# Second pass of a fused layer: a PSUM-held factor, totals in delta's banks, shifts moved to ScalarE, its order turned, one GpSimd wait

**Profile.** The page is one execution under the profiler, slowest core; times in us unless marked ns, Lnnn a source line. Parts: engine busy times, 40 slices in busy tenths (PEclk is TensorE's granted clock), DMA queues, the critical chain, the costliest instruction groups (busy, mean ns, idle before and its releaser), DMA issues.

```text
span 3463.7 us, 42418 instructions; the slowest of 8 cores (3444.0 to 3463.7 us)
## 1 busy us (share of the span) xinstructions
PE 3149.8 (91%) x14094; PEld 1393.7 (40%) x14378; DVE 1822.0 (53%) x2293; ACT 1060.6 (31%) x1452; POOL 1253.1 (36%) x897
## 2 busy tenths in 40 slices
PE   6898888888888866799999999999999999999997
PEld 2343333333333322344444444444444444444443
DVE  4448999999999822132333333333323345655653
ACT  4444555555666522211111111111111111111211
POOL 0235777777777701000110111111111144444443
PEclk9999999999999988899999999999999999999999
DMA  8963555444444379555554566656666576565554
GB/s 212 244 200 76 122 123 127 111 110 110 110 109 101 71 129 190 116 116 116 115 127 102 146 157 168 153 135 156 155 159 156 145 160 144 143 145 137 140 134 107
DMA packets 672583, 474.17 MB, mean 137 GB/s; under 512 B 584154, under 2 KB 584410, under 8 KB 672368
## 3 DMA queue, kind: packets, MB, share of 16 engines
q1 hardware_dynamic: 605168, 246.18, 35.1%
q0 software_dynamic: 67200, 225.26, 23.3%
HBM read 234.66 MB, written 109.05 MB: 99 GB/s over the span
## 4 chain that ended last, share of the span: by engine, by line
PE 65%; DVE 17%; issue 9%; DMA 3%; SPq 3%; ACT 2%; DVEq 1%; POOL 1%; ACTq 0%; POOLq 0%
PE PS L590 25%; PE PV L605 25%; PE EP L304 6%; DVE mv L808 4%; SPq L1371 3%; DVE x L771 2%; PE G L340 2%; DVE g L763 2%; DVE Cs L787 2%; PE Mq L574 2%; DVE x L747 2%; DVE dl L803 1%; DMA xqT<-sc_xn 1%; DVE bst L639 1%; DVE bst L640 1%
## 5 line engine op out<-in xcount | busy, mean ns | idle before, releaser
L590 PE MATMUL PS<-KT,qT 128*128 128x512 bf16 x4015 | 904.1, 380 | 13.3 <-ACT P L1113 8.9
L605 PE MATMUL PV<-V,PT 128*128 128x512 bf16 x4015 | 899.9, 379 | 4.3
L590 PEld LDWEIGHTS PS<-KT,qT 128*128 128x128 bf16 x4096 | 402.0, 98 | 495.7 <-issue 15.8
L869 DVE TENSOR_REDUCE mxs<-PS 128x1 f32<-128x1024 f32 x256 | 313.5, 1225 | 535.5 <-PE PS L590 535.5
L605 PEld LDWEIGHTS PV<-V,PT 128*128 128x128 bf16 x4096 | 400.5, 98 | 483.6
L1261 POOL DMA_DIRECT2D sc_z<-zs x96 | 51.8, 539 | 1179.3 <-PE PS L590 1116.0
L1113 ACT ACTIVATE P<-PS,nb 128x2048 bf16<-128x2048 f32 x128 | 250.0, 1953 | 372.8 <-DVE nb L882 372.6
L1108 ACT ACTIVATE al<-nb,nb 128x1 f32<-128x1 f32 x96 | 28.3, 295 | 893.9 <-DVE nb L885 893.9
L498 PE MATMUL PY<-WrT,xnT 128*128 128x512 bf16 x1002 | 269.9, 427 | 25.9 <-DVE x L771 23.7
L1175 POOL TENSOR_TENSOR ea<-dl,A_bc 128x1024 f32<-128x1024 f32 x64 | 174.1, 2721 | 256.1 <-ACT dl L1031 218.0
L304 PE MATMUL PF<-W_eff,xn2T 128*128 128x512 bf16 x1002 | 230.0, 379 | 1.2
(11 more groups left out here) (161 smaller groups left out, 3523.6 us busy)
## 6 DMA issues: line engine op xcount, KB each, us to landing
xr<-x SPq DMA_DIRECT2D x128, 512.0 KB, 4.0
sc_z<-zs POOLq DMA_DIRECT2D x96, 512.0 KB, 4.7
zl<-sc_z POOLq DMA_DIRECT2D x96, 512.0 KB, 5.9
qT<-sc_qT POOLq DMA_DIRECT2D x128, 256.0 KB, 5.0
sc_x<-x SPq DMA_DIRECT2D x64, 256.0 KB, 3.1
sc_xn<-xn3b SPq DMA_DIRECT2D x64, 256.0 KB, 2.1
V<-sc_xn POOLq DMA_DIRECT2D x64, 256.0 KB, 7.9
x2l<-sc_x POOLq DMA_DIRECT2D x32, 512.0 KB, 5.5
```

What stands on the lines that cost most here:

```text
L590: ins = t.matmul(PS[:, b * 512:(b + 1) * 512], qT[m % 3][:, c, :], KT[r % 2][:, c, b * 512:(b + 1) * 512], start=(c == 0), stop=(c == 7))
L605: ins = t.matmul(PV[:, h * 512:(h + 1) * 512], PT[n % 2][:, j, :], V[r % 2][:, j, h * 512:(h + 1) * 512], start=(j == 0), stop=(j == 15))
L869: v.reduce_max(mxs[:, m % 4, h:h + 1], PS[:, h * 1024:(h + 1) * 1024], AX).then_inc(mx_v, 1)
```

**Timings so far.**

| of the kernel before | value |
|---|---|
| time of the profiled execution; span of its slowest core | 3465.6 us; 3463.7 us |
| busy share of that span: PE, DVE, ACT, POOL | 91%, 53%, 31%, 36% |
| share of the chain that ended last: PE, DVE | 65%, 17% |
| busy us in 570 to 900 us: PE, DVE, ACT, POOL (of 330) | 277.9, 318.2, 198.5, 242.5 |
| VectorE's u1b, Cs, dl, x1 (L780, L787, L803, L771), mean | 1226, 1221, 1225, 1210 ns |
| GpSimd's four operations (L1175, L1181, L1187, L1192), mean | 2748, 3332, 2359, 2346 ns |
| TensorE's wait ahead of the totals (L484) for g, 570 to 900 us | 42.8 us in 22 waits |
| busy us in 1300 to 3464 us: PE (of 2164) | 2077.8 |

**Task.**

```python
def _layernorm(x, axis=-1, eps=1e-5): ...
def attn_a(x, ...):                      # x: (4, 8192, 1024)
    proj = x @ W_proj.T
    delta, Bs, Cs, residual = jnp.split(proj, 4, axis=-1)
    delta = softplus(delta @ W_delta.T + b_delta)
    A1 = A[0, 0]; B1 = Bp[0, :, 0]
    dA = jnp.exp(delta * A1) * B1
    dB = jnp.cumsum(delta * B1, axis=1)
    uC = jnp.sum(x * Cs, axis=1, keepdims=True)
    Csum = jnp.sum(Cs, axis=1, keepdims=True)
    return dA * uC + dB * Csum + residual * D
def ffn(h):  # W plus a low-rank product, and a bias
    return h @ W.T + b + h @ (up_aux @ (lora_up @ (lora_down @ down_aux))).T

x = x + attn_a(layernorm(x))
x = x + ffn(layernorm(x))
x = x + attention(layernorm(x))          # softmax(q k^T / 32) v
x = x + ffn(layernorm(x))
```

**Change tried.** B1*Csum is kept in PSUM: the table product writes BCp (the banks that PCs had) rather than BC in SBUF, and g is made from it. To free two banks for that, the totals of g go into PZ, the banks of delta's product, and TensorE's waits are changed for it. In the prelude, PU and PCs change places and the partial sums of rows come in another order. The shifts of the second and third layernorm, -mean * rstd, are no longer one VectorE operation each but two small ScalarE activations each. ScalarE's step has a new order: third layernorm first, softplus last and one tile further ahead. Before x1b, GpSimd waits until u1b of its step has been written.

```diff
--- before.py
+++ after.py
@@ -104,7 +104,7 @@
     rsum = base.new("rsum", [128, 8], F32)
     s_row = base.new("s_row", [2, 512], F32)
     scol = base.new("scol", [128, 8], F32)
-    mv2 = [base.new(f"mv2_{p}", [128, 4], F32) for p in range(2)]
+    mv2 = [base.new(f"mv2_{p}", [128, 6], F32) for p in range(2)]
     mv3 = [base.new(f"mv3_{p}", [128, 6], F32) for p in range(2)]
     mv4 = [base.new(f"mv4_{p}", [128, 4], F32) for p in range(2)]
     bqh = base.new("bqh", [128, 8, 2], BF16)
@@ -147,7 +147,7 @@
     xn_at = p1.at
     xn1 = [p1.new(f"xn1_{p}", [128, 1024], BF16) for p in range(NXN)]
     diag = nc.alloc_sbuf_tensor_at("diag", [128, 8, 128], F32, offset=xn_at)
-    junk1 = nc.alloc_sbuf_tensor_at("junk1", [128, 512], F32, offset=xn_at + 4096)
+    junk1 = nc.alloc_sbuf_tensor_at("junk1", [128, 512], F32, offset=xn_at + 6 * 2048)
     s_hi = nc.alloc_sbuf_tensor_at("s_hi", [128, 8, 128], BF16, offset=xn_at + 4 * 2048)
     s_lo = nc.alloc_sbuf_tensor_at("s_lo", [128, 8, 128], BF16, offset=xn_at + 5 * 2048)
     racc = p1.new("racc", [128, 3, 512], F32)
@@ -234,8 +234,8 @@
 
     G0, G1, G2, Srow, G3, G4, G5, rot = banks(("G0", 1), ("G1", 1), ("G2", 1), ("Srow", 1), ("G3", 1),
                                               ("G4", 1), ("G5", 1), ("rot", 1))
-    PF, Cc, PZ, PY = banks(("PF", 2), ("Cc", 2), ("PZ", 2), ("PY", 2))
-    PCs, PU, LoA, LoB = banks(("PCs", 2), ("PU", 2), ("LoA", 2), ("LoB", 2))
+    PF, BCp, PZ, PY = banks(("PF", 2), ("BCp", 2), ("PZ", 2), ("PY", 2))
+    PU, PCs, LoA, LoB = banks(("PU", 2), ("PCs", 2), ("LoA", 2), ("LoB", 2))
     Pc2, Pc, Ps0, Mq0, Mq1, Mq2, Mq3 = banks(("Pc2", 2), ("Pc", 1), ("Ps0", 1), ("Mq0", 1), ("Mq1", 1),
                                              ("Mq2", 1), ("Mq3", 1))
     Mq = [Mq0, Mq1, Mq2, Mq3]
...
@@ -429,8 +429,8 @@
     def tensor_sums(t):
 
         t.wait_ge(shl_v, 2)
-        t.wait_ge(row_v, 2)
-        t.wait_ge(prod_v, 2)
+        t.wait_ge(row_v, 1)
+        t.wait_ge(prod_v, 3)
         for h in range(2):
             for j, s_ in enumerate((s_hi, s_lo)):
                 for k in range(8):
@@ -449,7 +449,7 @@
 
     def tensor_uc(t):
         started = [False, False]
-        t.wait_ge(scol_v, 1)
+        t.wait_ge(row_v, 3)
         for j, (at_, first, n) in enumerate(PRODS):
             t.wait_ge(prod_v, j + 1)
             while n > 0:
@@ -469,19 +469,18 @@
             t.wait_ge(prod_v, 5)
             t.wait_ge(row_v, 5)
             t.wait_ge(f_cp, 16)
+        elif i == 1:
+            t.wait_ge(zb_v, 1)
         else:
-            t.wait_ge(zb_v, i)
+            t.wait_ge(cs_v, i - 1)
         product(t, PZ, lambda k: xnT[i % 5][:, k, :], halves(W_dd), z_mm)
 
     def tensor_total(t, i):
 
         t.wait_ge(g_v, i + 1)
-        if i == 0:
-            t.wait_ge(r2_v, 1)
-        else:
-            t.wait_ge(cs_v, i)
+        t.wait_ge(zb_v, min(i + 2, NT))
         for h in range(2):
-            ins = t.matmul(Cc[:, h * 512:(h + 1) * 512], ones_b, g_[i % 2][:, h * 512:(h + 1) * 512],
+            ins = t.matmul(PZ[:, h * 512:(h + 1) * 512], ones_b, g_[i % 2][:, h * 512:(h + 1) * 512],
                            start=True, stop=True)
         ins.then_inc(c_mm, 1)
 
@@ -507,7 +506,7 @@
         landed(t, xn2T_ld, i)
         if i == 0:
             t.wait_ge(stg_p, 16)
-            t.wait_ge(bc_v, 1)
+            t.wait_ge(r2_v, 1)
         else:
             t.wait_ge(x2_v, i)
         product(t, PF, lambda k: xn2T[i % 2][:, k, :], halves(W_eff), ff_mm)
@@ -517,7 +516,7 @@
         if u == 0:
             t.wait_ge(wqk_ld, 256)
         if u < 2:
-            t.wait_ge(zb_v, NT)
+            t.wait_ge(cs_v, NT - 1)
         elif u < 8:
             t.wait_ge(m_cp, u - 1)
         elif u in (10, 11):
@@ -689,6 +688,7 @@
         product_part(0, G0[:, :], 0)
         product_part(1, G1[:, :], 0)
         product_part(2, G2[:, 128:512], 1)
+        row_part(0, G2[:, :], 1, 1, 512)
         v.wait_ge(scol_mm, 1)
         v.tensor_copy(scol[:, 0:4], Srow[:, 0:8:2]).then_inc(scol_v, 1)
         v.tensor_copy(scol[:, 4:8], Srow[:, 1:8:2]).then_inc(scol_v, 1)
@@ -697,14 +697,13 @@
         v.wait_ge(shl_v, 1)
         v.tensor_sub(s_lo[:, :, :], scol[:, :].to_broadcast([128, 8, 128]), s_hi[:, :, :]).then_inc(shl_v, 1)
         add_rot(7, 1, rb_mm, rb_v)
+        row_part(1, G0[:, 128:512], 0, 1, 384)
+        row_part(2, G1[:, :], 0, 4, 512)
         v.wait_ge(g35_mm, 1)
         product_part(3, G3[:, 128:512], 2)
         product_part(4, G4[:, 128:512], 3)
         product_part(5, G5[:, 128:512], 4)
         add_rot(7, 2, rc_mm, rc_v)
-        row_part(0, G0[:, 128:512], 0, 1, 384)
-        row_part(1, G1[:, :], 0, 4, 512)
-        row_part(2, G2[:, :], 1, 1, 512)
         row_part(3, G3[:, :], 2, 2, 512)
         row_part(4, G4[:, :], 3, 3, 512)
         row_part(5, G5[:, :], 4, 4, 512)
@@ -731,7 +730,7 @@
     def vector_tables(v):
         v.wait_ge(row_ld, 80)
         v.wait_ge(cs_mm, 1)
-        v.tensor_mul(BC[:, :], BC[:, :], PCs[:, :]).then_inc(bc_v, 1)
+        v.tensor_mul(BCp[:, :], BC[:, :], PCs[:, :]).then_inc(bc_v, 1)
         v.wait_ge(uc_mm, 1)
         v.tensor_mul(R2[:, :], R2[:, :], PU[:, :]).then_inc(r2_v, 1)
 
@@ -760,7 +759,7 @@
             if i >= 2:
                 v.wait_ge(y_mm, i - 1)
                 v.wait_ge(c_mm, i - 1)
-            v.tensor_mul(g_[i % 2][:, :], D_[i % 2][:, :], BC[:, :]).then_inc(g_v, 1)
+            v.tensor_mul(g_[i % 2][:, :], D_[i % 2][:, :], BCp[:, :]).then_inc(g_v, 1)
 
         def x1_add(i):
             v.wait_ge(y_mm, i + 1)
@@ -782,15 +781,9 @@
         def carry(i):
             v.wait_ge(c_mm, i + 1)
             if i == 0:
-                v.tensor_copy(Cs[:, :], Cc[:, :]).then_inc(cs_v, 1)
+                v.tensor_copy(Cs[:, :], PZ[:, :]).then_inc(cs_v, 1)
             else:
-                v.tensor_add(Cs[:, :], Cs[:, :], Cc[:, :]).then_inc(cs_v, 1)
-
-        def shift3(i):
-            v.wait_ge(r3b_s, i + 1)
-            m = mv3[i % 2]
-            v.scalar_tensor_tensor(m[:, 3:4], m[:, 0:1], -1.0 / 1024.0, m[:, 2:3], ALU.mult,
-                                   ALU.mult).then_inc(nm3_v, 1)
+                v.tensor_add(Cs[:, :], Cs[:, :], PZ[:, :]).then_inc(cs_v, 1)
 
         def stats2(i):
             v.wait_ge(x1_v, i + 1)
@@ -801,11 +794,6 @@
             if i >= 2:
                 v.wait_ge(da_p, i - 1)
             v.tensor_add(D_[i % 2][:, :], PZ[:, :], bd_bc[:, :]).then_inc(zb_v, 1)
-
-        def shift2(i):
-            v.wait_ge(r2b_s, i + 1)
-            m = mv2[i % 2]
-            v.scalar_tensor_tensor(m[:, 3:4], m[:, 0:1], -1.0, m[:, 2:3], ALU.mult, ALU.mult).then_inc(nm2_v, 1)
 
         def prepare_qk():
 
@@ -828,14 +816,10 @@
                 scaled(n + 3)
             if 0 <= n + 2 < NT:
                 x1_add(n + 2)
-            if n >= 1:
-                shift3(n - 1)
             if 0 <= n + 2 < NT:
                 stats2(n + 2)
             if n + 4 < NT:
                 delta_in(n + 4)
-            if 0 <= n + 2 < NT:
-                shift2(n + 2)
             if n == 8:
                 prepare_qk()
 
@@ -1037,11 +1021,14 @@
         def normal2(i):
             s.wait_ge(mv2_v, i + 1)
             m = mv2[i % 2]
+            s.activation(m[:, 3:4], m[:, 0:1], AF.Identity, scale=-1.0).then_inc(n2_s, 1)
             inv_std(s, m[:, 1:2], m[:, 2:3], r2a_s, r2b_s, i + 1, 1)
-            s.wait_ge(nm2_v, i + 1)
+            s.wait_ge(r2b_s, i + 1)
+            s.activation(m[:, 4:5], m[:, 3:4], AF.Identity, scale=m[:, 2:3]).then_inc(n2_s, 1)
+            s.wait_ge(n2_s, 2 * i + 2)
             if i >= 1:
                 landed(s, xn2T_ld, i - 1)
-            s.activation(xn2b[:, :], x1[i % 2][:, :], AF.Identity, bias=m[:, 3:4],
+            s.activation(xn2b[:, :], x1[i % 2][:, :], AF.Identity, bias=m[:, 4:5],
                          scale=m[:, 2:3]).then_inc(xn2_s, 1)
 
         def rstd3(i):
@@ -1050,18 +1037,21 @@
             if i >= 1:
                 s.wait_ge(q3_s, i)
             s.activation(sq3[:, :], x2[i % 2][:, :], AF.Square, accum_out=m[:, 1:2]).then_inc(q3_s, 1)
+            s.activation(m[:, 3:4], m[:, 0:1], AF.Identity, scale=-1.0 / 1024.0).then_inc(n3_s, 1)
             s.wait_ge(q3_s, i + 1)
             s.wait_ge(e3_v, i + 1)
             s.activation(m[:, 2:3], m[:, 1:2], AF.Ln, bias=m[:, 4:5], scale=1.0 / 1024.0).then_inc(r3a_s, 1)
             s.wait_ge(r3a_s, i + 1)
             s.activation(m[:, 2:3], m[:, 2:3], AF.Exp, scale=-0.5).then_inc(r3b_s, 1)
+            s.wait_ge(r3b_s, i + 1)
+            s.activation(m[:, 5:6], m[:, 3:4], AF.Identity, scale=m[:, 2:3]).then_inc(n3_s, 1)
 
         def normal3(i):
-            s.wait_ge(nm3_v, i + 1)
+            s.wait_ge(n3_s, 2 * i + 2)
             m = mv3[i % 2]
             if i >= 2:
                 landed(s, xn3_st, i - 2)
-            s.activation(xn3b[i % 2][:, :], x2[i % 2][:, :], AF.Identity, bias=m[:, 3:4],
```

(18 more changed lines are left out.)

**Estimate beforehand.** The prediction took TensorE to bound the second pass at 12.3 us a step: 2.27 us less than 14.57, over about 62 steps 141 us off 3465.5, so about 3325 us, between 3285 and 3385 us.

**Outcome.** Change in run time: -4.2%.

The changed kernel takes 3321 us (3319.68 and 3321.58 us), the kernel before 3465.5 us. The ratio is 0.958, with a 95% interval of 0.954 to 0.962. Executions in which a die had a lower granted clock, up to 3778 us for the changed kernel and up to 3859 us for the one before, are left out of every time and ratio here. The forecast was 3325 us.

What follows compares the result with a forecast made beforehand.

Steps and rivals of the forecast that it cites:

- g from 3.37 to 1.2 us, and 3.35 us of shifts off VectorE, 5.5 us in all: Second pass, VectorE: product g costs 1.2 us with BC in PSUM, and shifts of 2.18 and 1.17 us leave; 5.5 us off.
- This leaves VectorE 9.1 us of a 14.57 us step: Second pass: with 5.5 us of operations shortened or moved away, VectorE needs 9.1 us of the 14.57 us step.
- TensorE is the limit, at 12.3 us: Second pass: TensorE's busy time of 12.3 us a step, some 11.5 at full clock, sets the new step at 12.3 us.
- the forecast's way to end slower: Second pass: softplus, A1 product, u1b and x1b form a closed chain of 15 us a step; about 3490 us, slower chance 0.04.
- ScalarE needs 10.5 to 11 us, GpSimd 10.7: Second pass, per step: ScalarE goes from 8.8 to 10.5 to 11 us with four small activations added; GpSimd needs 10.7 us.
- The prelude counts for nothing: Prelude: its turned order was put at nothing in the forecast time.
- The table in PSUM frees g, 2.17 us a step: Second pass, VectorE: with BC in PSUM, g falls from 3.37 to an estimated 1.2 us, 2.17 us off VectorE's step.

**Why the prediction was right.**

The forecast was 3325 us, the measured time 3321. The main cause is the one that the forecast put first, VectorE rid of operations that stood behind GpSimd, and of these the two 128x1 layernorm shifts carry most: moved to ScalarE alone they take 2.9% off the kernel before (3374.0 against 3474.2 us), and put back on VectorE alone they take the whole gain from the changed kernel (3472.7 us, a ratio of 1.000 to the kernel before where the changed kernel has 0.958). Put back, they cost most through ScalarE, which then stood for 4.7 us a step for one of them, and less through their own 1.26 us on VectorE. Several steps of the argument were off, and two of them cancel: TensorE's floor was put too high, and the chain through the other engines that sets the step was left out of the sum. That the number came within 5 us is luck.

- *g from 3.37 to 1.2 us, and 3.35 us of shifts off VectorE, 5.5 us in all.* The sizes hold: g measured 1.21 us and the shifts' operations are gone.
- *This leaves VectorE 9.1 us of a 14.57 us step.* This step failed. VectorE was busy for 310.3 of 330 us, and the step is 12.25 us. Of the 5.5 us, 2.7 came back on the operations left: u1b (the carry plus x), with both sources in SBUF, went from 1.23 to 2.99 us behind GpSimd's product with A1, and the small variance operation from 0.16 to 1.07 us behind GpSimd's last sum. The forecast counted how long the blocked operations had been, and not that GpSimd's 9.5 us a step would meet others.
- *TensorE is the limit, at 12.3 us.* Failed as a cause, though the number is near. TensorE's 12.3 us were taken at a granted clock of 0.94. The forecast had 11.5 us at full clock beside them and did not use it: at 1.00 TensorE is busy for 309.3 / 330 of 12.25, or 11.5 us, and it waited 0.87 us in most steps. The limit is the ring: statistics on VectorE, second layernorm and softplus on ScalarE, product with A1 on GpSimd, then u1b, g and x1 on VectorE. With the softplus put ahead of the second layernorm, which starts the product earlier, the mean step fell from 12.19 to 11.56 us and the time to 3282 us, with TensorE busy for 329 of 330 us. So the forecast's way to end slower, a closed chain of softplus, product with A1, u1b and the bias sum x1b, is near to what sets the step; but the bias sum is not in it, the statistics and the second layernorm are, and it takes 12.25 us, not 15. The changed kernel left 1.4% there (ratios 0.958 and 0.945).
- *ScalarE needs 10.5 to 11 us, GpSimd 10.7.* Too high: 254.8 and 256.6 of 330 us are 9.5 us a step each. GpSimd's 10.7 held time in which it was blocked itself: two of its four operations took 2.75 and 3.33 us before, all four 2.35 to 2.39 after. It changed nothing in the sum.
- *The prelude counts for nothing.* Nearly: from VectorE's first operation on the first pass's sums to R, the table of uC, it took 35.9 us in the kernel before (247.15 to 283.10) and 31.7 in the changed one (243.68 to 275.39), 4.2 us less. What follows the last carry took 7.7 us longer.
- *The table in PSUM frees g, 2.17 us a step.* This depends on the rest. With GpSimd's wait, ScalarE's order and the shifts as in the changed kernel, g took 1.21 us from SBUF too, and the table put back there cost 0.14 us a step (12.33 against 12.19) and nothing clear of noise in time (ratio 0.961, one run, against 0.958): the wait makes x1b, GpSimd's bias sum, come behind g. Without wait and order, table, totals and prelude together were worth 59 us (3374.0 to 3314.8). With the shifts on VectorE the table was worth 48 us (3520.5 to 3472.7), since the third layernorm's shift then stood behind the longer x1b. Order and wait added nothing that shows once the table was in PSUM (ratio 0.954 without them, 0.958 with them, the intervals overlap). With table and shifts both back, what is left of the change makes the kernel 1.35% slower than before.

The Trainium skill, page "SBUF — State Buffer", section "Who interferes with whom", says that a VectorE instruction with two SBUF inputs contends with a GpSimd instruction that reads SBUF, and that issue order decides who blocks. The changed kernel's trace agrees: u1b, issued at 723.90 behind GpSimd's product from 723.65, took 3.19 us; issued at 736.15, ahead of the product at 736.19, it took 1.23 us and the product 3.41. Without GpSimd's added wait one case differs, and there the measurement decides: u1b, pending from 443.86, was also held up by GpSimd's operations that started after it, at 444.75 and 447.07.

**What to carry to other kernels.**

An operation of VectorE that is longer than its size should be read beside GpSimd's timeline; once it is gone, the next operation with all sources in SBUF may pay in its place, so ask what GpSimd will meet then. A 128x1 operation that another engine waits for in the middle of its program is priced by that engine's standstill, not by its own length: here 1.26 us of shifts kept ScalarE standing for 4.7 us and made every step 2.4 us longer. And when an engine's busy time is taken as a floor for a faster kernel, take it at the clock that it will have when it no longer waits.

**What the runs showed of the hardware.**

- A pending VectorE operation isn't always served after one GpSimd operation: with GpSimd's added wait and ScalarE's new order taken back, u1b stood through three of GpSimd's in a row, 6.65 us for 1.23 us of work. In the changed kernel its longest was 3.40 us.
- TensorE's granted clock was not lower where its idle time was longer in sum. In the kernel before, from 570 to 900 us, it was busy for 277.9 us, its waits ahead of the column totals of g were up to 2.8 us long, the clock was 0.94, and the matmuls of y took 429 ns in the mean (379 ns in the changed kernel, at 1.00, which is the level of 2.4 GHz throughout). With the shifts put back on VectorE in the changed kernel, at the same 14.6 us a step, it was busy for only 261.0 us, but its waits were mostly 1.4 and 1.6 us long, 2.0 at the most, and the clock was 0.99. No run varied the length of the waits alone, so that this is what the clock followed is not shown.
